# Order of TensorE's operations in the score phase of a gated cross-attention layer: like tile shapes set side by side

## The edit

Four lines of the function `step` of TensorE's program change places. `scores(c, 1)` moves ahead of the transposes of the maxima, `scores(c, 3)` ahead of the first `values_rest`, and `values_rest(c, 3)` ahead of `scores(c, 8)`. No operation is added or taken out, and no wait is changed.

```diff
                 scores(c, 0)
+                scores(c, 1)
                 max_transposed(c, 1, first)
-                scores(c, 1)
                 if last:
...
                     transpose_x(c + 1, psF[:, 1:3, :], ln1_out, xT_ps)
                 scores(c, 2)
+                scores(c, 3)
                 values_rest(c, 0, first, last)
-                scores(c, 3)
                 values_rest(c, 1, first, last)
                 scores(c, 4)
...
                     project_k(b + 1)
                 if last:
                     out_tile(LAST - 1, 2, 3, 5)
+                values_rest(c, 3, first, last)
                 scores(c, 8)
-                values_rest(c, 3, first, last)
                 scores(c, 9)
                 values_rest(c, 2, first, last)
```

## The computation

```python
h = layernorm(x)
q = xpos(split_heads((h @ Wq.T + bq) * scaling), downscale=False)
k = xpos(split_heads(ctx @ Wk.T + bk), downscale=True)
v = split_heads(ctx @ Wv.T + bv)
attn = softmax(q @ k.T) @ v                      # 154 keys for each query
x = x + tanh(g_xattn) * (merge_heads(attn) @ Wo.T + bo)
# two-layer MoLE feed-forward: a base matrix and three routed LoRA experts in each layer
x = x + tanh(g_ffn) * mole(relu(mole(layernorm(x), W1, b1, A1, B1, R1)), W2, b2, A2, B2, R2)
```

## The kernel as it stood

| | before |
|---|---|
| time, median of 3 runs | 531.51 us (530.65 to 532.06) |
| profiled execution: time, span | 530.21 us, 528.4 us |
| mean granted TensorE clock | 0.963 |
| busy TensorE (matmul) | 486.6 us, 92% of the span |
| busy VectorE | 380.0 us, 72% |
| busy ScalarE | 205.3 us, 39% |
| chain that ended last, by engine | PE 77%, DVE 14%, ACT 3%, issue 2%, DMA 2% |

### Its profile

How to read it: one execution, slowest core, us unless ns; L and a number is a source line. 1 busy time by engine, 2 the same in 40 slices (tenths; PEclk the granted TensorE clock), 3 DMA queues, 4 the chain that set the end, 5 groups by cost and what they waited for, 6 DMA issues and landing times.

```text
span 528.4 us, 7891 instructions
## 1 busy us (share of the span) xinstructions
PE 486.6 (92%) x3032; PEld 353.5 (67%) x3032; DVE 380.0 (72%) x896; ACT 205.3 (39%) x325; POOL 70.5 (13%) x118
## 2 busy tenths in 40 slices
PE   4449939999999999999999999999999999999997
PEld 3335336847876597847876597847876597748796
DVE  4746586958897697958897697958897687925543
ACT  6333522571227412571227412571227412460320
POOL 6363020020202011020202011020202010020000
PEclk9956977999999999999999999999999999999999
DMA  8461140106002140207102140206002040200011
GB/s 320 130 204 43 40 122 2 37 18 190 17 1 82 41 122 1 78 18 186 20 1 82 41 122 1 81 14 189 17 1 82 1 122 1 78 5 1 1 42 40
DMA packets 20385, 34.30 MB, mean 65 GB/s; under 512 B 5588, under 2 KB 9500, under 8 KB 20220
## 3 DMA queue, kind: packets, MB, share of 16 engines
q1 hardware_dynamic: 12704, 16.28, 11.2%
q10 hardware_dynamic: 7644, 17.52, 10.4%
HBM read 14.28 MB, written 4.19 MB: 35 GB/s over the span
## 4 chain that ended last, share of the span: by engine, by line
PE 77%; DVE 14%; ACT 3%; issue 2%; DMA 2%; POOL 1%; SPq 1%; ACTq 0%; DVEq 0%
PE psF L1228 17%; PE psF L1191 13%; PE psX L1211 7%; PE psO L1310 5%; PE psX L1287 4%; PE psX L1118 4%; PE psX L1101 4%; PE psX L1282 4%; PE psF L1302 3%; PE psO L1302 3%; DVE max_t L832 3%; PE psF L1197 3%; DVE xT_lo L765 2%; PE psF L1064 1%; PE psX L1191 1%
## 5 line engine op out<-in xcount | busy, mean ns | idle before, releaser
L832 DVE TENSOR_REDUCE max_t<-psX 128x4 fp32r<-128x616 f32 x128 | 98.9, 795 | 13.1 <-PE psX L1211 11.5
L1211 PE MATMUL psX<-km,qT 128*128 128x308 f32 x256 | 65.6, 346 | 15.8 <-DMA qT<-probs 10.9
L1228 PE MATMUL psF<-w_hi,h_hi 128*128 128x284 f32 (+1 forms) x240 | 72.5, 302 | 0.1
L1228 PE MATMUL psF<-w_lo,h_hi 128*128 128x284 f32 (+1 forms) x240 | 70.3, 293 | 0.0
L1228 PE MATMUL psF<-w_hi,h_lo 128*128 128x284 f32 (+1 forms) x240 | 70.1, 292 | 0.0
L1211 PEld LDWEIGHTS psX<-km,qT 128*128 128x128 f32 x256 | 48.0, 206 | 32.0 <-DVE max_t L832 12.0
L625 ACT ACTIVATE probs<-psX 128x1024 f32<-128x1024 f32 x64 | 64.2, 1025 | 10.9 <-PE psX L1287 10.6
L543 ACT ACTIVATE h_hi<-psF 128x512 fp32r<-128x512 f32 x59 | 34.4, 595 | 55.9 <-PE psF L1197 55.9
L1228 PEld LDWEIGHTS psF<-w_hi,h_hi 128*128 128x128 f32 x240 | 45.1, 188 | 6.0 <-issue 6.0
L402 POOL TENSOR_TENSOR x<-x,tab 128x256 f32<-128x256 f32 x32 | 22.3, 726 | 183.1 <-DMA x<-in_x_dram 183.1
L825 DVE SCALAR_TENSOR_TENSOR h_lo<-psF,h_hi 128x512 fp32r<-128x512 f32 x59 | 39.7, 683 | 8.0 <-ACT h_hi L543 8.0
(11 more groups left out here) (170 smaller groups left out, 881.2 us busy)
## 6 DMA issues: line engine op xcount, KB each, us to landing
qT<-probs SPq DMA_DIRECT2D x32, 256.0 KB
qT<-probs ACTq DMA_DIRECT2D x16, 256.0 KB
x<-in_x_dram ACTq DMA_DIRECT2D x8, 512.0 KB, 3.4
x_ln<-in_x_dram ACTq DMA_DIRECT2D x7, 512.0 KB, 4.1
out_dram<-x ACTq DMA_DIRECT2D x7, 512.0 KB, 2.9
turn<-in_turns_dram SPq DMA_DIRECT2D x2, 512.0 KB, 6.7
heads_t<-in_w_dram SPq DMA_DIRECT2D x1, 1024.0 KB, 8.3
heads_t<-in_w_dram SPq DMA_DIRECT2D x1, 994.0 KB, 7.0
```

What stands on the lines that cost most here:

```text
L832: V.tensor_reduce(max_t[:, k, half, :].rearrange("p (h g) -> p g h", h=2)[:, 2 * j:2 * j + 2, :], psX[:, 2 * j:2 * j + 2, 0:2 * S].rearran ...
L1211: ins = mm(psX[:, g % 4, 0:2 * S].rearrange("p (h s) -> p h s", h=2), qT[:, g, tokens(k)], km[:, g, :, 0:S], start=True, stop=True)
L1228: ins = mm(out_bank(d, k)[:, cs], a[:, m, tokens(k)], w[:, m, cs], start=m == 0 and i == 0, stop=m == HT - 1 and i == 2)
```

## Measured

Faster: a run takes 1.4% less time than it did.

The kernel after takes 524.10 us (median of four runs, 523.47 to 525.65) against 531.78 us before on the same chip (four runs). The ratio is 0.9862 with a 95% interval of 0.9834 to 0.9891, which is 5.8 to 8.8 us less. The profiled execution took 524.56 us, its span is 522.7 us, and its mean granted TensorE clock is 0.966.

What follows compares the result with a forecast made beforehand. TensorE was taken to bound the score phase, so shortening its sequence should reach the end. 531.5 - 6.0 (merges) - 2.6 (filled waits) + 1.4 (scores 3 waiting) = 524.3 us, taken as 524.0 us, range 521.5 to 528.5.

Steps and rivals of the forecast that it cites:

- TensorE bounds the phase, so its own shortening reaches the end: Score phase: TensorE is busy almost without a gap, ScalarE's exponentials wait for it but for one place; shortening reaches the end.
- A change of shape costs about 0.11 us: Main pairs of 64-row matmuls: 0.44 us between 128-row operations, 0.33 us behind like shapes, so about 0.11 us per change.
- a merge takes away about three, 0.3 us: Score phase: merging two pairs and the two operations between them removes three edges or nearly so; 20 x 0.3 = 6.0 us.
- The third move: Around scores 8: a third merge of 0.3 us in four steps; a filled wait in four others, 4 x 0.64 = 2.6 us.
- The opening: Start of each of eight steps: two merges, scores 0 with 1 and scores 2 with 3, at 0.3 us each.
- scores 3 waiting about 0.2 us on the second exponential: Opening: scores 3, now following scores 2, needs the second exponential and waits about 0.2 us in seven steps, 1.4 us back.

## Looking back

### Why the prediction was right, and what in it was mis-sized

The kernel takes 7.7 us less, with an interval of 5.8 to 8.8 us, and the traces account for 6.0 us of it, all in TensorE's score phase. The main cause is that fewer changes of tile shape stand between its matmuls: a main pair of 64-row matmuls with its neighbour pair takes 0.67 us where two single ones between 128-row operations took 0.87 us, and the values' passes beside a like neighbour take 0.96 us instead of 1.05 us. One merge of this kind (two score calls set side by side, and with them the two operations that stood between) is worth 0.38 us. Of the 6.0 us, 3.7 us come from such merges, and 2.3 us from four steps in which a values' pass now fills a wait for an exponential. A kernel in the old order, but with the main pairs made into 128-row matmuls of the neighbours' shape, shows the cause from the other side: it took 529.18 us against 531.51 us, although those pairs did twice the work.

**TensorE bounds the phase, so its own shortening reaches the end: right.** The gains inside the eight score phases add up to 6.0 us, and the spans of the two profiled executions differ by 5.7 us. The next step starts as much sooner as the phase got shorter: the phase lost 0.90 us in step 2 and 0.49 us in step 1, and from their scores 0 to the next step's it takes 56.80 us instead of 57.69 us and 60.71 us instead of 61.20 us.

**A change of shape costs about 0.11 us, and a merge takes away about three, 0.3 us: right in kind, both terms wrong, and the errors partly cancel.** The 0.11 us was read from the slot of the 64-row pair alone. The 128-row operation on the other side of the change loses about 0.1 us too (1.05 us between two unlike neighbours, 0.96 us beside one), so a change costs about 0.19 us. And a merge takes away two changes, not three: from the transposes to scores 4 five stood in the old order, and three are left. Two at 0.19 us are the 0.38 us measured where no wait interferes. The Trainium skill, page "TensorEngine Tiling (Array Packing)", section "Key Properties", says that changing the tiling mode drains TensorE, and names no price. The traces agree in that each change costs time, about 0.19 us here (half of 0.38 us).

**The third move, the values' rest 3 ahead of scores 8: right in both its parts.** It was forecast at 4 x 0.3 us of shape in the odd steps and 4 x 0.64 us of a filled wait in the even ones, 3.8 us. With this move alone the kernel took 527.42 us against 531.51 us, and its stretch got 0.38 us shorter in the odd and 0.58 us in the even steps, again 3.8 us. That the odd steps won, where TensorE had not stood idle before, shows that it was not only the waits for exponentials.

**The opening: the step that was mis-sized.** Two merges in each of eight steps (scores 0 with 1, scores 2 with 3) were put at 4.8 us, less 1.4 us for scores 3 waiting about 0.2 us on the second exponential, 3.4 us in sum. It gave 2.1 us. The move of scores 1 ahead of the transposes brought nothing: undone in the kernel after, every stretch of steps 1 to 7 stayed as it was to a few hundredths of a microsecond. In the steps 1 to 6 scores 3 cannot start before the second exponential has ended, 3.2 us behind the start of scores 0 in even steps. In odd steps that is 0.2 us later, since ScalarE first issues two loads of the next context, and there the second move gained only 0.10 to 0.15 us. With the transposes let go sooner, scores 2 starts 2.57 us behind scores 0 and scores 3 could follow 0.33 us later, at 2.9 us, 0.3 us (odd steps: 0.5 us) before the exponential has ended. And a pair that starts behind a wait stands alone again, so the price is higher still: in that kernel scores 2 to scores 4 takes 3.00 us in even and 3.20 us in odd steps, and 2.58 us in the last step, which has no such wait. The wait cost 0.4 us in an even step and 0.6 us in an odd one, not 0.2 us. This closes the account of steps 1 to 7: fourteen merges at 0.38 us are 5.3 us, three waits of 0.4 us and three of 0.6 us take 3.1 us, the last step loses one merge to VectorE (below), and 1.8 us are left, as measured.

ScalarE's two lines in step 4 of the kernel after show the bound (scores 0 starts at 280.47 us, and the first exponential at its end):

```profile
281.71 1.02 ACT L625 ACTIVATE probs_r<-psX 128x1024 f32<-128x1024 f32 x1 [0.34 <-PE psX L1282]
282.63 1.02 ACT L625 ACTIVATE probs<-psX 128x1024 f32<-128x1024 f32 x1
```

The second ends at 283.65 us, 3.18 us behind the start of scores 0, and no order of the transposes moves that, since ScalarE goes from the first to the second without a pause. In step 5, an odd one, scores 0 starts at 337.27 us, and the first exponential starts 1.44 us behind it instead of 1.24 us, right after the second of the two loads is issued:

```profile
338.23 0.43 ACTq L477 DMA_DIRECT2D x_ln<-in_ctx_dram  x1
338.71 1.02 ACT L625 ACTIVATE probs_r<-psX 128x1024 f32<-128x1024 f32 x1 [0.54 <-PE psX L1287]
```

**Not foreseen: a wait for VectorE.** The transposes of the input, reached sooner, waited 0.15 us for VectorE to free their banks. In the steps 1 to 6 this is harmless. With that wait taken away by letting each half of the transposes wait for its own bank, the kernel took 524.58 us against 524.10 us: scores 2 started 0.37 us sooner, and scores 3 waited for the exponential, so that the values' passes started where they had. In the last step, which has output tiles in the place of the transposes, TensorE stands 0.24 us for the same result of VectorE, no exponential binds there, and the merge of scores 0 and 1 is lost to it. This was read from the trace and not tested by a run.

**The sum.** 7.2 us was forecast from terms and 6.0 us is found in the traces, so that 524.0 us came so close to 524.10 us is in part luck. Three of the four runs of the kernel after had a mean granted clock of 0.966; thirteen runs of the kernel before had 0.961 to 0.963, with a median of 531.51 us. The one run of the kernel after at 0.963 took 525.65 us, 5.9 us less, which is about what the traces account for.

### What to carry to other kernels

On a TensorE that never rests, look at start-to-start times of small operations between others: where the same pair holds the engine longer between unlike neighbours than beside a like one, grouping by tile shape is worth the difference, here 0.38 us for a group. Before counting each such group, find what ends last in its stretch: here one group of three ran into the next engine's result, and the time it freed went into a wait. An independent operation of another shape in front of a wait served best here, 0.58 us against 0.38 us, since it fills the wait and groups the two behind it.

### What the runs showed of the hardware

A pair of 64-row matmuls on the two halves of the rows takes as long as one 128-row matmul of 512 columns: the four pairs of scores 0 and the edges around them took 1.13 us before, one more pair added 0.23 us (scores 0 and 1 side by side: 1.36 us), and one 128-row matmul of the hidden layer in the stretch ahead holds TensorE 0.23 us from start to start (274.64 to 274.87 us in the kernel before). The Trainium skill, page "TensorE: Matmul & The Clock Gate", section "Part 3: Packing small matmuls — row/col tiling", says that matmuls on distinct row groups run side by side; the traces agree. Unexpected was how much of that is lost at once when the pair stands alone: two changes of shape around it cost some 0.4 us, nearly twice what the pair itself takes. In the old order the packed pair was therefore no better than two full 128-row matmuls in sequence, and slightly worse, 531.51 us against 529.18 us.

At a change of shape the weight load is no longer hidden either. In step 4 of the kernel before, the weights of scores 6, which stand behind matmuls of their own shape, start to load 0.24 us ahead of their matmuls (291.21 and 291.45 us); those of scores 3, behind a 128-row operation, start together with theirs (both at 287.51 us). How much of the 0.19 us is this load, and how much the matmuls before running out, no run here separates.
